# A language-model block on one core: first gates by halves, copies and low halves on other engines, the order of routing and turning back changed, loops written out

**Trace summary.** How to read it: one execution, slowest core, us unless ns; L and a number is a source line. 1 busy time by engine, 2 the same in 40 slices (tenths; PEclk the granted TensorE clock), 3 DMA queues, 4 the chain that set the end, 5 groups by cost and what they waited for, 6 DMA issues and landing times.

```text
span 342.0 us, 4315 instructions
## 1 busy us (share of the span) xinstructions
PE 304.8 (89%) x1446; PEld 247.0 (72%) x1446; DVE 228.7 (67%) x422; ACT 129.7 (38%) x201; POOL 125.3 (37%) x109
## 2 busy tenths in 40 slices
PE   0577974999799999999799999998899998999996
PEld 0356853877578877888578877886688876888884
DVE  5576889697878996306968996348626998344331
ACT  5133953671571822222471732123363621112210
POOL 7788879855700254000700353007000361001230
PEclk9999898799999999999999999999999999999999
DMA  4275510022000001100000001100000001200002
GB/s 112 82 267 169 211 63 1 7 78 79 0 3 0 0 2 52 70 0 0 0 0 0 0 0 61 63 1 0 0 3 0 0 2 46 77 3 0 0 31 92
DMA packets 6591, 13.47 MB, mean 39 GB/s; under 512 B 1738, under 2 KB 2073, under 8 KB 6576
## 3 DMA queue, kind: packets, MB, share of 16 engines
q1 hardware_dynamic: 4352, 10.05, 8.2%
q0 software_dynamic: 1792, 2.91, 3.0%
q10 hardware_dynamic: 432, 0.33, 0.3%
HBM read 10.90 MB, written 4.19 MB: 44 GB/s over the span
## 4 chain that ended last, share of the span: by engine, by line
PE 50%; DVE 19%; issue 14%; POOL 11%; DMA 1%; ACT 1%; POOLq 0%; DVEq 0%
PE ring L281 10%; PE ring L282 10%; PE ring L283 10%; POOL xg_lo L1230 5%; PE rows L281 4%; PE rows L283 4%; PE rows L282 4%; DVE chan L839 3%; PE turn L312 3%; DVE normed L798 3%; DVE chan L856 3%; POOL rstd L1207 2%; POOL hidden L1177 2%; PE turn L343 1%; DVE chan L851 1%
## 5 line engine op out<-in xcount | busy, mean ns | idle before, releaser
L1230 POOL TENSOR_TENSOR xg_lo<-prod,xg_hi 128x512 fp32r<-128x512 f32 x20 | 33.2, 1670 | 84.3 <-ACT xg_hi L652 84.3
L281 PE MATMUL ring<-x_hi,ffn_hi 128*128 128x512 f32 x144 | 56.9, 395 | 0.0
L283 PE MATMUL ring<-x_hi,ffn_lo 128*128 128x512 f32 x144 | 56.3, 391 | 0.0
L282 PE MATMUL ring<-x_lo,ffn_hi 128*128 128x512 f32 x144 | 56.1, 390 | 0.0
L281 PE MATMUL ring<-xg_hi,win_hi 128*128 128x512 f32 (+1 forms) x108 | 41.0, 380 | 0.0
L1204 POOL TENSOR_SCALAR rstd<-moments 128x4 f32<-128x4 f32 (+1 forms) x9 | 2.4, 262 | 104.2 <-DVE moments L775 104.1
L283 PE MATMUL ring<-xg_hi,win_lo 128*128 128x512 f32 (+1 forms) x108 | 39.6, 367 | 0.0
L282 PE MATMUL ring<-xg_lo,win_hi 128*128 128x512 f32 (+1 forms) x108 | 39.6, 366 | 0.0
L281 PE MATMUL rows<-ffn_hi,xg_hi 128*128 128x512 f32 x80 | 32.6, 407 | 1.5 <-POOL xg_lo L1230 1.5
L312 PE MATMUL turn<-ident,normed 128*128 128x128 f32 x120 | 18.9, 289 | 15.7 <-DVE normed L798 7.4
L798 DVE TENSOR_SCALAR normed<-hidden,moments,rstd 128x512 f32<-128x512 f32 (+1 forms) x32 | 26.2, 839 | 9.1 <-POOL rstd L1207 8.7
(11 more groups left out here) (149 smaller groups left out, 615.7 us busy)
## 6 DMA issues: line engine op xcount, KB each, us to landing
out<-hidden SPq DMA_DIRECT2D x16, 256.0 KB, 2.0
hidden<-w_ffn SPq DMA_DIRECT2D x4, 512.0 KB, 6.0
decay<-w_in SPq DMA_DIRECT2D x2, 512.0 KB, 4.8
mix<-w_in SPq DMA_DIRECT2D x2, 512.0 KB, 6.5
prod<-w_ffn SPq DMA_DIRECT2D x2, 512.0 KB, 3.7
chan<-w_ffn SPq DMA_DIRECT2D x1, 512.0 KB, 3.5
chan<-proj ACTq DMA_DIRECT2D x1, 256.0 KB
latents<-codebook,image_idx POOLq DMA_INDIRECT x16, 2.9
```

Source lines behind the costliest of these rows:

```text
L281: pe.matmul(acc, w_hi, x_hi, start=first, stop=False)
L282: pe.matmul(acc, w_hi, x_lo, start=False, stop=False)
L283: return pe.matmul(acc, w_lo, x_hi, start=False, stop=last)
L1230: pool.tensor_tensor(xg_lo[:, c, :], prod[:, c % 3, :], xg_hi[:, c, :].bitcast(F32), ALU.subtract)\
```

**Timings so far.**

| | kernel before |
|---|---|
| time of the profiled execution | 343.81 us, its span 342.0 us |
| TensorE (PE) busy | 304.8 us, 89% |
| its weight loads (PEld) | 247.0 us, 72% |
| VectorE (DVE) busy | 228.7 us, 67% |
| ScalarE (ACT) busy | 129.7 us, 38% |
| GpSimd (POOL) busy | 125.3 us, 37% |
| chain that ended last | PE 50%, DVE 19%, issue 14%, POOL 11% |
| moved | 13.47 MB, 39 GB/s |

**Computes.**

```python
h = tok_emb[text] or codebook[image] @ proj.T          # by the kind of token
n = layernorm(h)
gates = n @ W_in.T                                     # 512 -> 1024
gate_x, gate_a = sigmoid(gates[:512]), sigmoid(gates[512:])
log_a = -8 * gate_a * softplus(a_param)
a, b = exp(log_a), sqrt(1 - exp(2 * log_a)) * gate_x * n
h = h + scan(a, b)                                     # s[t] = a[t] * s[t-1] + b[t]
n = layernorm(h)
w = the two largest of softmax(n @ G), the rest 0      # routing
gated = silu(n @ gate_w.T) * (n @ up_w.T)              # 8 experts of 64
h = h + (gated * w) @ down_w + (n @ lora_A.T * w) @ lora_B
```

**Patch.**

- First block: gate groups 0 to 3 are computed on tokens 0 to 255 first, then on 256 to 511; tile by tile the norm, the gate weights and their low halves are taken in another order, and the second piece of gate weights is loaded ahead of the text rows.
- The whole normalised rows for the recurrence's input are copied from PSUM by ScalarE into a new tile (`x_full`), where GpSimd added the high and low parts; for block 0 the copies go to `chan`.
- The low halves of the expert products, of the last four gate weights and of the last two expert weight pieces go from GpSimd to VectorE.
- For blocks 1 and 2 the scan is turned back behind the products down of the block before, into the four ring banks; in block 3 partly among the experts. Router and routing of blocks 1 and 2 go among the next block's gates, of block 3 into the last products down of block 2; banks and the order of the spreads change, with LoRA's weighing before the fourth expert pair.
- `hidden` holds three blocks, not four, and is stored and used again; loops over blocks are written out, and waits are on constants. `keep_warm` runs 8 times, not 14 and 4.

```diff
-            def whole_x(b, c):
-                ...
-                pool.tensor_tensor(chan[:, c, :], x_hi[:, c, :].bitcast(F32),
-                                   x_lo[:, c, :].bitcast(F32), ALU.add).then_inc(x1_ready, 1)
+            def full_1(b, j):
+                if j == 0 and b > 1:
+                    act.wait_ge(gated, KC * b)
+                act.wait_ge(x1_lo_ready, TT * b + j + 1)
+                act.activation((x_full if b else chan)[:, :, j * P:(j + 1) * P],
+                               turn_1_bank(b, j)[:, :].rearrange("p (c t) -> p c t", c=KC),
+                               ACT.Copy).then_inc(x1_full, 1)
...
-                    pool.wait_ge(prod_hi_ready, GC * b + n + 1)
-                    pool.tensor_tensor(xg_lo[:, c, :], prod[:, c % 3, :],
-                                       xg_hi[:, c, :].bitcast(F32), ALU.subtract)
+            def low_prod(b, c):
+                dve.wait_ge(prod_hi_ready, GC * b + AT[c] + 1)
+                dve.tensor_tensor(xg_lo[:, c, :], prod[:, c % 3, :],
+                                  xg_hi[:, c, :].bitcast(F32), ALU.subtract)\
+                    .then_inc(prod_lo_ready, 1)
...
             turn_1(0, 0)
             turn_1(0, 1)
-            keep_warm(4)
+            keep_warm(8)
+            pe.wait_ge(x1_lo_ready, 2)
+            for m in range(KC):
+                gate_weights(m)
+                gate_group(0, m, halves(0), True)
             turn_1(0, 2)
             turn_1(0, 3)
-            gate(0, 0)
-            gate(0, 1)
+            pe.wait_ge(x1_lo_ready, 4)
+            gate_group(0, 0, halves(1))
+            gate_group(0, 1, halves(1))
...
-            with pe.Fori(0, NB - 2) as i:
-                gates(i + 1, True)
-                router_logits(i, True)
-                project(i + 2, 2)
-                experts(i, True)
-                down(i, True, False)
...
+            gate(2, 0)
+            gate(2, 1)
+            gate(2, 2)
+            turn_2(1, 0)
+            turn_2(1, 1)
+            gate(2, 3)
+            turn_2(1, 2)
+            turn_2(1, 3)
+            gate(2, 4)
+            pe.wait_ge(x2_lo_ready, 2 * TT)
+            turn_latents(3)
+            router_logits(1)
+            gate(2, 5)
+            project(3, 0)
+            turn_logits(1)
+            gate(2, 6)
+            project(3, 2)
+            gate(2, 7)
+            experts(1)
+            down(1)
...
             def down(b):
+                if b < NB - 2:
+                    first_downs(b)
+                    turn_1(b + 2, 0)
+                    turn_1(b + 2, 1)
+                    for t in range(TT):
+                        turn_back(b + 1, t)
+                    pe.wait_ge(finished, TT * b + 1)
+                    down_part(b, 2, 0, GC)
+                    turn_1(b + 2, 2)
+                    pe.wait_ge(finished, TT * b + 2)
+                    down_part(b, 3, 0, GC)
                     turn_1(b + 2, 3)
...
             def experts(b):
...
                 weigh(b, 0)
-                if recur_next:
+                if more:
                     recur(b + 1, 0)
+                low_prod(b, 0)
+                if more:
                     recur(b + 1, 1)
+                if early:
+                    silu_gate(b, 1)
+                    silu_up(b, 1)
+                weigh(b, 1)
+                if more:
+                    recur(b + 1, 2)
+                low_prod(b, 1)
```

More of the change, by code:

```diff
@@ L347, in gate, with turn_back @@
-            def gate(b, m):
[L350 to L356, removed]
+            def turn_back(b, t):
+                if t == 0:
+                    pe.wait_ge(scanned, KC * (b + 1))
+                    if b == 0:
+                        pe.wait_ge(x1_full, 2 * TT)
+                if 0 < b < NB - 1:
+                    pe.wait_ge(weighted, GC * b)
+                elif b and t >= 2:
+                    pe.wait_ge(mixed, TT * b + t - 1)
+                for c in range(KC):
+                    mm = pe.transpose(back_bank(b, t)[:, c * P:(c + 1) * P],
+                                      chan[:, c, t * P:(t + 1) * P], ident[:, :])
+                mm.then_inc(scan_turned, 1)
@@ new lines, in gate_group, with gate_weights @@
+            def gate_group(b, m, at, first_half=False):
+                x_hi, x_lo = x1_buffers(b)
+                for k in range(KC):
+                    mm = split_product(ring[m % 4][:, at], win_hi[:, m, k, :],
+                                       win_lo[:, m, k, :], x_hi[:, k, at], x_lo[:, k, at],
+                                       k == 0, k == KC - 1)
+                if not first_half:
+                    mm.then_inc(gate_done, 1)
+            def gate_weights(m):
+                pe.wait_ge(win_hi_ready, m + 1)
+                pe.wait_ge(win_lo_ready, m + 1)
@@ L357, in gate, with halves @@
+            def halves(h):
+                return slice(h * BT // 2, (h + 1) * BT // 2)
+            def gate(b, m):
                 if m >= 4:
                     pe.wait_ge(tanh_done, 2 * KC * b + m - 3)
[L359 to L394, removed]
+                elif b == 1:
+                    pe.wait_ge(tanh_done, m + 5)
+                elif b > 1:
+                    pe.wait_ge(mixed, TT * (b - 1) + m + 1)
@@ L396, in expert @@
+                if b and m == 0:
+                    pe.wait_ge(x1_lo_ready, TT * b + 2)
+                    gate_group(b, m, halves(0), True)
+                    pe.wait_ge(x1_lo_ready, TT * b + 4)
+                    gate_group(b, m, halves(1))
+                else:
+                    gate_group(b, m, slice(0, BT))
             def expert(b, c, g, bank):
@@ L415, in router_logits @@
                 pe.wait_ge(x2_lo_ready, TT * (b + 1))
-                for k in range(KC):
-                    mm = pe.matmul(ring[0][:, :], router_w[:, k * 2 * E:k * 2 * E + P],
-                                   x2_lo[:, k, :], start=False, stop=(k == KC - 1))
-                mm.then_inc(logits_done, 1)
-            def experts(b, after_gates):
-                def gate_read(m):
-                    if after_gates:
-                        pe.wait_ge(tanh_done, 2 * KC * (b + 1) + m + 1)
-                gate_read(5)
-                expert(b, 0, 0, 1)
-                pe.wait_ge(logits_copied, b + 1)
-                register_wait_ends(pe)
+                for x in (x2_hi, x2_lo):
+                    for k in range(KC):
+                        mm = pe.matmul(turn[0][:, :], router_w[:, k * 2 * E:k * 2 * E + P],
+                                       x[:, k, :], start=(x is x2_hi and k == 0),
+                                       stop=(x is x2_lo and k == KC - 1))
@@ L461, in experts, with gate_part, up_part, spread_to @@
-                pe.wait_ge(up_used, KC * b + 3)
-                spread(3, 2)
+            def experts(b):
+                early = b in EARLY
+                gates_of, ups_of = BANK_GATE[early], BANK_UP[early]
+                def gate_part(c):
+                    expert(b, c, 0, gates_of[c])
+                def up_part(c):
+                    expert(b, c, 1, ups_of[c])
+                def spread_to(c):
+                    spread(BANK_SPREAD[early][c], c)
+                def gates_read(m):
+                    if b < NB - 1:
+                        pe.wait_ge(tanh_done, 2 * KC * (b + 1) + m + 5)
+                gates_read(0)
+                gate_part(0)
+                gates_read(1)
+                if early:
+                    turn_weights(b)
+                    up_part(0)
+                    gates_read(2)
+                    pe.wait_ge(weights_T_ready, b + 1)
+                    spread_to(0)
+                    gates_read(3)
+                    gate_part(1)
+                    pe.wait_ge(gate_used, KC * b + 1)
+                    up_part(1)
+                    pe.wait_ge(up_used, KC * b + 1)
+                    spread_to(1)
+                    pe.wait_ge(weighted, GC * b + 1)
+                    gate_part(2)
+                    pe.wait_ge(gate_used, KC * b + 2)
+                    up_part(2)
+                    pe.wait_ge(up_used, KC * b + 2)
+                    spread_to(2)
+                else:
+                    if b == 0:
+                        turn_logits(b)
+                    up_part(0)
+                    gates_read(3)
+                    gate_part(1)
+                    turn_weights(b)
+                    gates_read(2)
+                    up_part(1)
+                    pe.wait_ge(weights_T_ready, b + 1)
+                    pe.wait_ge(gate_used, KC * b + 1)
+                    spread_to(0)
+                    pe.wait_ge(up_used, KC * b + 1)
+                    spread_to(1)
+                    pe.wait_ge(gate_used, KC * b + 2)
+                    gate_part(2)
+                    pe.wait_ge(up_used, KC * b + 2)
+                    up_part(2)
+                    pe.wait_ge(weighted, GC * b + 1)
+                    spread_to(2)
@@ L550, in _ @@
             turn_1(1, 1)
+            gate_weights(6)
```

(290 more changed lines are left out.)

611 lines of the change are left out of this document (263 added, 348 removed).

**After the run.** New time over old: 0.951, so faster.

The changed kernel takes 326.88 us (median of 4 runs, 326.32 to 327.14), the kernel before 343.55 us on the same chip: a ratio of 0.951 (95% interval 0.948 to 0.954), or 16.7 us less. The forecast was 327.

What follows compares the result with a forecast made beforehand. TensorE was taken to bound the kernel nearly everywhere, busy 304.8 of 342.0 us. About 19 us won in all, less some 3 of new waits, made 16 and so 327 us, range 317 to 338 with 8 chances in 10.

Steps and rivals of the forecast that it cites:

- The 15.7 us that the turned rows waited: TensorE's wait at the ends of later gate sets, for normalising and low halves of turned rows: 15.7 us in all.
- Some 16 us more VectorE work: Work inherited from GpSimd, about 0.61 us each on VectorE; mostly hidden by TensorE slack, 4 to 5 us in first 97.
- About 9 us from the first two blocks: Idle time at 46 to 61 and 78 to 97 us, lowered clock and earlier start: about 9 us back.
- 2.2 us at each of two later gate sets: End of later gates: idle waits removed by turning the scan back behind the experts and covering the second norm.
- About 2 us more in each of the three remaining experts and down stages: Three remaining experts and down stages: about 2 us back in each.
- Some 3 us of new waits: Taken off the sum of about 19 us won, for waits the change adds: some 3 us.
- The other side, 349 us: VectorE, with 16 us more work, paces every block and TensorE waits for weighted products: 349 us; slower by over 1%, 0.07.

**Why the prediction came out right, and which step of it failed.**

The total was forecast at 327 us and measured at 326.88. The sum behind it was not right in all its parts: 9, 4.4 and 6 us back and 3 us of new waits were summed, and 10.2, 6.1, 2.2 and 1.6 were measured. The misses cancel, so that the total fits this closely is luck. The 15.7 us that the turned rows waited in the kernel before, which the prediction put at the ends of the gate sets, lay there only for 6.8 us; 8.0 lay in the first 60 us.

**The main cause.** GpSimd's elementwise work was taken off the stretches where VectorE sets the pace, and TensorE's holes there were filled by gate groups on half the tokens; 10.2 of the 16.7 us come before the experts of block 0 start (99.4 to 89.2 us), 6.1 from the gates of the two later blocks. That GpSimd's work is a cause was tested: with sixteen adds on GpSimd for which nobody waits, the kernel took 333.9 us, and VectorE was busy 229.5 us in place of 219.1, for the same work; with the normalised rows added up by GpSimd again, 335.2 us. Not all of these 7 to 8 us are VectorE's being held up: TensorE waits 1.7 us more for norms in the first and 2.8 in the second, and in both 2.4 us for latents whose split stands behind the adds in GpSimd's own queue. That the halves are one too: with groups 1 to 3 of the first block on all tokens at once, 331.8 us. Of the 10.2 us before the experts of block 0, the rows added up by GpSimd again cost 3.7 and the groups on all tokens 3.0 (without a later start); some 3.5 remain, if the two add up, which no run divides between the earlier first gate product, the weights' low halves and the order of the norms.

**"Some 16 us more VectorE work": this step failed.** The prediction priced the work that VectorE inherits at what it costs there, 0.61 us each, and added it. The work costs about that: 18.8 us by the durations (twenty product halves of 0.68, four of gate weights of 0.69, and two of expert pieces, twice as wide, of 1.22). Yet VectorE's busy time fell by 9.6 us: by 11.2 up to the experts of block 0 and by 7.6 in the gates of blocks 2 and 3, while it rose by 9.3 in the experts and down stages, where the product halves went. What was left out: VectorE's own operations had been held up by GpSimd's. The groups of the trace before had it, with norms at a mean of 839 ns, gatings (L839) at about 1.23 us and low halves of expert pieces at 1.94 us; they take 601, 0.69 and 1.22 once GpSimd is quiet. The Trainium skill, page "SBUF — State Buffer", section "Who interferes with whom", states that the two engines share a port pair as an exclusive lock: an instruction of VectorE with two SBUF inputs contends there with one of GpSimd that reads SBUF, and one in a mode that uses both port pairs contends with GpSimd. The traces agree: norms and operations on two SBUF tiles grew (with the low halves of the products back on GpSimd, the recurrence's products took 874 ns for 681), and VectorE's products with one operand in PSUM stayed at 0.68 us in every run. The scan on two SBUF tiles did not grow, 1.28 us in every run, beside GpSimd's low halves too.

**About 9 us from the first two blocks: right in size,** 10.2 measured, of which 2 to 3 are an earlier first gate product (25.8 to 22.7 us, 23.3 to 23.6 in most later runs of the variants). But the reason given, that 4 to 5 us more VectorE work would fall there and still fit, was the reverse: VectorE is busy 65.9 us up to the experts of block 0, 77.1 before. How much of it belongs to the weights' low halves, which also left GpSimd, was not tried.

**2.2 us at each of two later gate sets: right in mechanism, too small.** They gave 2.9 and 3.2 us, and TensorE is busy through both without a gap. Which part of the change did it differs: in block 3 the order alone is enough, since with the adds back on GpSimd that gate set lost nothing (26.47 against 26.45 us); in block 2 the old order without GpSimd's adds already kept some 2 of the 2.9.

**About 2 us more in each of the three remaining experts and down stages: mis-sized.** They gave 1.5, 0.8 and nothing, 2.2 us where some 6 were summed. TensorE was already busy for 42.7 of 43.5 us in block 1's before, and for 46.5 of 47.9 in block 2's; in the last, 3 us lie behind TensorE's last product in both kernels.

**Some 3 us of new waits: 1.6 measured,** the growth of the experts and down of block 0, whose routing is still late: 1.1 us for the routing weights and 0.8 in three waits for products, where the kernel before had one wait of 0.7. With the routing of blocks 1 and 2 put among their experts too, their stages were 3.5 us longer each.

**The other side, 349 us, with VectorE as the pace in every block,** did not come, though VectorE is busier among the experts than before: in block 1 for 34.3 us of 43.3 where it was 32.6 of 43.5, and TensorE is busy there without a gap. So VectorE had room there. Freeing it of the product halves did not help: with those on GpSimd the kernel took 329.1 us, not faster and not clearly slower than with the whole change.

**What to carry to other kernels.**

Before work goes from GpSimd to VectorE, look in the timeline at what VectorE's operations on SBUF take beside GpSimd's and away from them: the difference belongs to the price, and can turn its sign. Test such a suspicion with work that nobody waits for; it separates an engine's occupation from the wait for its result. Then look where the time was lost: here a good part was other work that had to queue behind it. And when an order is changed in several places, put each back by itself before giving it credit: of the 6.3 us that early routing is worth here, some 4 only make up for what the new order costs without it.

**What the runs showed of the hardware that was not expected.**

- Sixteen adds of 128x512 on GpSimd, 22.8 us of its time, made VectorE some 10 us longer though no data passed between them; a pair of norms took 2.94 us beside two adds that took 2.71, and 1.00 alone. In the kernel after, one norm took 2.01 us beside a GpSimd memset of 1.81, which reads no tile.
- The cost runs both ways: an add of 128x512 took 1.43 us on average and a product's low half 1.64 on GpSimd, with single ones at 2.27 beside VectorE's recurrence, where the shortest took 1.28.
- A hole of 2.9 us in TensorE's work early in the kernel, at 28 us with the halves left out, cost more than itself: the products behind it came at 0.43 us each and not at 0.23, at the lower of the clock's two levels (1.2 and 2.4 GHz), with a granted clock of 0.91 over 20 to 60 us. The Trainium skill, page "TensorE: Matmul & The Clock Gate", section "Part 1: The HAM clock gate", ties the level to how busy the engine has lately been; the same slow products follow the idle 2.2 us at 45 us in the kernel after, so the trace agrees. Not every such hole costs this: with the old order in blocks 2 and 3, the same wait of 2.20 us, at 46 us, was followed by products at 0.23 us each.
